# Weighting routed expert outputs at eviction, and fetching half of a token's rows by an adding gather

## The edit

The weight of each slot is computed on TensorE (three f16 parts of the weight, one sum per slot) and applied by ScalarE when it evicts a tile, so the stored rows are weighted. The third and fourth row of a token are gathered with an addition onto the first and the second. `at_pos` is made by four wide operations instead of 32, and the token number moves to a new tile, `at_token`.

```diff
-        y4 = place(BIG + 16384, "y4", [P, C, TOPK0, D])
+        y2 = place(BIG + 16384, "y2", [P, C, 2, D])
+        at_w = place(BIG + 49152, "at_w", [P, 3, CK, TILES0], F16)
...
# GpSimd, after all tiles are stored
-            for c in range(C):
-                for k in range(TOPK0):
+            def gathers(c, ks):
+
+                for k in ks:
+                    if k >= 2:
+                        pool.wait_ge(s_yg[c], 32)
                     q = c * TOPK0 + k
-                    nc.gpsimd.indirect_dma_start(out=y4[:, c, k, :], out_offset=None, in_=yd0.ap(),
-                                                 in_offset=bass.IndirectOffsetOnAxis(ap=slot4_i[:, q:q + 1], axis=0))\
-                        .then_inc(s_yg[c], 16)
+                    nc.gpsimd.indirect_dma_start(out=y2[:, c, k % 2, :], out_offset=None, in_=yd0.ap(),
+                                                 in_offset=bass.IndirectOffsetOnAxis(ap=slot4_i[:, q:q + 1], axis=0),
+                                                 compute_op=ALU.bypass if k < 2 else ALU.add).then_inc(s_yg[c], 16)
+
+            for p in range(B):
+                for ks in ((0, 1), (2, 3)):
+                    for c in range(p * CB, (p + 1) * CB):
+                        gathers(c, ks)
...
# ScalarE
-                nc.scalar.copy(y0[i % YBUF][:], ps[:, 6 + i % 2, 0:D]).then_inc(s_y0, 1)
+                if i == 0:
+                    act.wait_ge(s_wslot, 1)
+                nc.scalar.activation(y0[i % YBUF][:], ps[:, 6 + i % 2, 0:D], ACT.Copy,
+                                     scale=wslot[:, i:i + 1]).then_inc(s_y0, 1)
...
# VectorE
+            def weights_of_slots():
+
+                w = w4[:].rearrange("p c k -> p (c k)")
+                dve.wait_ge(s_kvmm, C)
+                step(nc.vector.tensor_copy(wpart[0][:], w))
+                step(nc.vector.tensor_tensor(wleft[:], w, wpart[0][:], ALU.subtract))
+                step(nc.vector.tensor_scalar(wpart[1][:], wleft[:], WSCALE, None, ALU.mult))
+                step(nc.vector.scalar_tensor_tensor(wleft[:], wleft[:], WSCALE, wpart[1][:], ALU.mult, ALU.subtract))
+                step(nc.vector.tensor_scalar(wpart[2][:], wleft[:], WSCALE, None, ALU.mult))
+                for i in range(3):
+                    nc.vector.tensor_tensor(at_w[:, i], at_tile[:], bc(wpart[i][:], TILES0), ALU.mult)\
+                        .then_inc(s_atc, 1)
+
+            def weights_out():
+
+                dve.wait_ge(s_src, 2)
+                hi, mid, lo = [ps[:, 7, i * TILES0:(i + 1) * TILES0] for i in range(3)]
+                step(nc.vector.tensor_copy(wslot[:], lo))
+                step(nc.vector.scalar_tensor_tensor(wslot[:], wslot[:], 1.0 / WSCALE, mid, ALU.mult, ALU.add))
+                nc.vector.scalar_tensor_tensor(wslot[:], wslot[:], 1.0 / WSCALE, hi, ALU.mult, ALU.add)\
+                    .then_inc(s_wslot, 1)
...
+                token = token_idx[:].unsqueeze(2).to_broadcast([P, C, TOPK0 * TILES0])
+                dve.wait_ge(s_dn, 2)
+                nc.vector.tensor_tensor(at_token[:].rearrange("p (c k) t -> p c (k t)", c=C),
+                                        at_tile[:].rearrange("p (c k) t -> p c (k t)", c=C), token, ALU.mult)
...
-            def sources_of_slots(c):
-
-                for q in range(c * TOPK0, (c + 1) * TOPK0):
-                    ins = nc.vector.tensor_scalar(at_pos[:, q, :], pos_idx[:], pos4[:, q:q + 1], token_idx[:, c:c + 1],
-                                                  ALU.is_equal, ALU.mult)
-                ins.then_inc(s_atc, 1)
+            def sources_of_slots(h):
+
+                q = slice(h * CK // 4, (h + 1) * CK // 4)
+                nc.vector.tensor_tensor(at_pos[:, q, :], pos_idx[:].unsqueeze(1).to_broadcast([P, CK // 4, P]),
+                                        bc(pos4[:, q], P), ALU.is_equal).then_inc(s_atc, 1)
...
# experts_out(c)
-                for k in range(TOPK0):
-                    ins = nc.vector.scalar_tensor_tensor(X[:, c, :], y4[:, c, k, :], w4[:, c, k:k + 1], X[:, c, :],
-                                                         ALU.mult, ALU.add)
-                    if k < TOPK0 - 1:
-                        step(ins)
-                ins.then_inc(s_moe, 1)
+                step(nc.vector.tensor_tensor(X[:, c, :], X[:, c, :], y2[:, c, 0, :], ALU.add))
+                nc.vector.tensor_tensor(X[:, c, :], X[:, c, :], y2[:, c, 1, :], ALU.add).then_inc(s_moe, 1)
...
             nc.vector.tensor_copy(src0_i[:], ps[:, 1, 0:TILES0]).then_inc(s_src0, 1)
+            weights_of_slots()
             experts_of_tiles(last_tile)
             combine(1)
+            weights_out()
...
# TensorE
-                    ins = nc.tensor.matmul(ps[:, 1, 0:TILES0], at_pos[:, q, :], at_tile[:, q, :],
+                    ins = nc.tensor.matmul(ps[:, 1, 0:TILES0], at_pos[:, q, :], at_token[:, q, :],
                                            start=q == 0, stop=q == CK - 1)
...
+            def slot_weights():
+
+                pe.wait_ge(s_atc, 7)
+                pe.wait_ge(s_ktc, C)
+                for q in range(CK):
+                    ins = nc.tensor.matmul(ps[:, 7, 0:3 * TILES0], at_pos[:, q, :], at_w[:, :, q, :],
+                                           start=q == 0, stop=q == CK - 1)
+                ins.then_inc(s_src, 1)
...
             pe.wait_ge(s_ktc, C)
+            slot_weights()
             tile0_turn(0)
             tile0_turn(1)
```

More of the change, by code:

```diff
@@ L60, in program @@
     XBUF, YBUF = 6, 4
+    WSCALE = 2048.0
     JOB, n = {}, 0
@@ L188, in program @@
         QCT = place(BIG + 45056, "QCT", [P, KC, T], BF16)
-        y4 = place(BIG + 16384, "y4", [P, C, TOPK0, D])
+        y2 = place(BIG + 16384, "y2", [P, C, 2, D])
+        at_w = place(BIG + 49152, "at_w", [P, 3, CK, TILES0], F16)
+        wpart = [place(BIG + 58176 + 64 * i, f"wpart{i}", [P, CK], F16) for i in range(3)]
+        wslot = place(BIG + 61440, "wslot", [P, TILES0])
+        wleft = tile4
         CXT = place(BIG + 49152, "CXT", [P, KC, T])
@@ L203, in program @@
         hF = [place(SM + 20480 + 2048 * i, f"hF{i}", [P, HALF]) for i in range(2)]
+        at_token = place(SM + 20480, "at_token", [P, CK, TILES0], F16)
         QT = place(SM + 24576, "QT", [P, HP, T], F16)
@@ L222, in program @@
         slot_of = place(LA, "slot_of", [P, C, TOPK0, E0])
-        before_end = place(LA, "before_end", [P, TILES0, E0])
+        before_end = place(BIG + 58368, "before_end", [P, TILES0, E0])
         at_tile = place(LA + 8192, "at_tile", [P, CK, TILES0], F16)
@@ L366, in program @@
         s_src0 = sem("s_src0")
+        s_wslot = sem("s_wslot")
         s_texp0 = sem("s_texp0")
@@ L1281, in _ @@
             last_tile = slots_of_tokens()
-            for c in range(C):
-                sources_of_slots(c)
+            for h in range(4):
+                sources_of_slots(h)
             top_weights()
@@ L1728, in sources @@
             def sources(c):
-                pe.wait_ge(s_atc, c + 1)
+                if c % CB == 0:
+                    pe.wait_ge(s_atc, c // CB + 1)
                 for q in range(c * TOPK0, (c + 1) * TOPK0):
-                    ins = nc.tensor.matmul(ps[:, 1, 0:TILES0], at_pos[:, q, :], at_tile[:, q, :],
+                    ins = nc.tensor.matmul(ps[:, 1, 0:TILES0], at_pos[:, q, :], at_token[:, q, :],
                                            start=q == 0, stop=q == CK - 1)
@@ L1799, in tile0_down @@
                     pe.wait_ge(s_y0, i - 1)
+                elif i:
+                    pe.wait_ge(s_wslot, 1)
                 nc.tensor.matmul(ps[:, 6 + i % 2, 0:D], h0T[i % 2][:], W0[:, e, 2, :], start=True, stop=True)\
```

## The computation

```python
x = x + jnp.tanh(g_xattn[0]) * _L0_xattn_ref(_layernorm(x), ctx_2048)
x = x + jnp.tanh(g_ffn[0]) * _L0_ffn_ref(_layernorm(x), ...)
x = x + jnp.tanh(g_xattn[1]) * _L1_xattn_ref(_layernorm(x), ctx_2048, ...)
x = x + jnp.tanh(g_ffn[1]) * _L1_ffn_ref(_layernorm(x), ...)

def _L0_ffn_ref(x, w_router, we1, we3, we2, ws1, ws3, ws2):
    probs = jax.nn.softmax(xt @ w_router, axis=-1)
    top_w, top_i = jax.lax.top_k(probs, 4)
    top_w = top_w / jnp.sum(top_w, axis=-1, keepdims=True)
    cw = jnp.zeros((T, E)).at[jnp.arange(T)[:, None], top_i].add(top_w)
    g = silu(einsum('td,edh->teh', xt, we1)) * einsum('td,edh->teh', xt, we3)
    moe_out = einsum('teh,ehd->td', g * cw[:, :, None], we2)
    shared = silu(xt @ ws1) * (xt @ ws3) @ ws2
    return shared / 5 + moe_out * 4 / 5
```

## Baseline

| What | Value |
|---|---|
| median of 3 runs | 518.48 us (518.13 to 523.1) |
| profiled execution: time, span | 518.28 us, 516.5 us |
| TensorE matmul busy | 390.5 us (76%) |
| VectorE busy | 297.0 us (57%) |
| ScalarE busy | 187.0 us (36%) |
| GpSimd busy | 173.2 us (34%) |
| gathers of rows for the tiles | 47, 962 ns each on GpSimd |
| gathers of expert outputs | 32, 977 ns each on GpSimd |
| eviction of `y0` | 47, 372 ns each on ScalarE |

### Profiler output for the unedited kernel

One profiled execution on the slowest core, in us unless ns is written; L12 is line 12 of the kernel. 1 busy time (PEld: TensorE's weight loads), 2 busy tenths in 40 slices (PEclk: granted clock), 3 DMA queues, 4 the chain that ended last, 5 costly groups with the idle time before them and its releaser, 6 DMA issues.

```text
span 516.5 us, 7305 instructions
## 1 busy us (share of the span) xinstructions
PE 390.5 (76%) x2252; PEld 266.6 (52%) x2252; DVE 297.0 (57%) x810; ACT 187.0 (36%) x376; POOL 173.2 (34%) x249
## 2 busy tenths in 40 slices
PE   2232699669988999822259788888788999999980
PEld 1221457458876888721125444444667555556660
DVE  3999458645566543798774487844876222222243
ACT  1761574614433342110529545556321121112110
POOL 9432453475544505774435202212014000000032
PEclk9955699869999999985557999999889999999995
DMA  7917810045545642332930300112702011111114
GB/s 230 309 54 208 256 56 2 0 103 164 164 129 152 118 122 83 104 102 64 413 123 1 127 38 2 32 32 90 236 11 94 9 48 53 42 42 41 32 54 130
DMA packets 46758, 52.54 MB, mean 102 GB/s; under 512 B 5017, under 2 KB 41633, under 8 KB 46722
## 3 DMA queue, kind: packets, MB, share of 16 engines
q1 hardware_dynamic: 42162, 39.62, 23.7%
q0 software_dynamic: 4560, 12.46, 9.5%
HBM read 38.83 MB, written 13.24 MB: 101 GB/s over the span
## 4 chain that ended last, share of the span: by engine, by line
PE 50%; DVE 27%; issue 7%; POOL 6%; DMA 5%; ACT 4%; POOLq 0%; DVEq 0%
PE ps L2045 10%; PE ps L1578 9%; PE ps L1784 8%; PE ps L2064 5%; DVE mx L1377 4%; PE ps L1800 4%; PE ps L1935 3%; PE ps L1593 2%; POOL y L647 2%; PE ps L1595 2%; PE ps L1594 2%; DVE X L1255 2%; DVE X L1233 1%; PE ps L1709 1%; ACT XN L713 1%
## 5 line engine op out<-in xcount | busy, mean ns | idle before, releaser
L638 POOL DMA_INDIRECT x<-tokens,src_i x47 | 45.2, 962 | 35.0 <-PE ps L1578 29.0
L2045 PE MATMUL ps<-WG,xtT 128*128 x120 | 56.4, 593 | 0.5 <-ACT xtT L955 0.5
L1784 PE MATMUL ps<-W,x0T 128*128 x188 | 50.0, 390 | 1.7 <-issue 1.7
L1377 DVE TENSOR_REDUCE mx<-ps 128x4 f32<-128x1024 f32 x32 | 38.6, 1220 | 19.3 <-PE ps L1892 19.2
L691 POOL DMA_INDIRECT XN<-expert_out,slot_i x8 | 7.9, 988 | 105.6 <-DMA expert_out<-yt 103.5
L1545 DVE TENSOR_TENSOR ht<-QC,ps 128x512 f32<-128x512 f32 x15 | 10.3, 687 | 54.1 <-ACT QC L964 54.1
L919 ACT ACTIVATE PT<-ps 128x1024 f32<-128x1024 f32 x32 | 32.7, 1026 | 22.6 <-PE ps L1914 22.5
L647 POOL DMA_INDIRECT y<-expert_out,slot_i x32 | 31.3, 977 | 27.0 <-DMA expert_out<-y 17.6
L1784 PEld LDWEIGHTS ps<-W,x0T 128*128 128x128 f32 x188 | 36.5, 196 | 7.0 <-issue 2.1
L1935 PE MATMUL ps<-PT,V 128*32 128x256 f32 x256 | 34.3, 387 | 2.4 <-DVE X L1420 1.2
L1314 DVE COPY h0T<-ps 128x128 f32<-128x128 f32 x47 | 13.7, 292 | 33.9 <-PE ps L1578 33.8
(11 more groups left out here) (312 smaller groups left out, 893.9 us busy)
## 6 DMA issues: line engine op xcount, KB each, us to landing
WG<-in_L_ffn_gate_up_proj SPq DMA_DIRECT2D x8, 1024.0 KB, 8.1
W<-in_L_ffn_we SPq DMA_DIRECT2D x48, 128.0 KB, 2.9
expert_out<-y SPq DMA_DIRECT2D x47, 128.0 KB, 1.9
WD<-in_L_ffn_down_proj SPq DMA_DIRECT2D x8, 512.0 KB, 8.3
dispatched<-QXT SPq DMA_DIRECT2D x1, 1920.0 KB, 8.1
xt<-dispatched SPq DMA_DIRECT2D x15, 128.0 KB, 2.2
expert_out<-yt SPq DMA_DIRECT2D x15, 128.0 KB, 1.7
CX<-in_ctx SPq DMA_DIRECT2D x1, 1024.0 KB, 5.6
```

The lines of the kernel that those rows point to most:

```text
L638: nc.gpsimd.indirect_dma_start(out=x0[i % XBUF][:], out_offset=None, in_=xn_d.ap(), in_offset=bass.IndirectOffsetOnAxis(ap=src0_i[:, i:i + ...
L1377: nc.vector.tensor_reduce(mx[:, c2, 4 * q:4 * q + 4].rearrange("p (i two) -> p two i", two=2), ps[:, bank:bank + 2, :].rearrange("p a (i m ...
L1784: ins = nc.tensor.matmul(ps[:, i % 2, 0:2 * P], x0T[i % 2][:, k, :], W0[:, e, k, :], start=(k == 0), stop=(k == KC - 1))
L2045: ins = nc.tensor.matmul(ps[:, 2 * (i % 2) + half, :], xtT[i % 2][:, k, :], WG[:, e, k, half * I1:(half + 1) * I1], start=(k == 0), stop=( ...
```

## Forecast, written ahead of the run

It took the path near its end to be bound by the lead-in to the 47 expert tiles and the fetch of their rows: 518.5 + 3 + 5 = 526.5 us, said as 527, range 520 to 534.

## On the chip

New time over old: 1.0238, so slower.

The changed kernel takes 531.66 us (median of four runs, 530.14 to 533.01), against 518.87 us before in the runs beside it: a ratio of 1.0238, with a 95% interval of 1.0199 to 1.0276. It is slower by about 12.8 us.

A forecast was written before the change was run, and what follows sets the result against it.

The forecast's parts named there:

- 518.5 + 3 + 5: Whole kernel: time before, plus 3 us for the lead-in, plus 5 us for the fetch; 526.5 us, said as 527.
- waits of 6.4 us: Fetch: adding gathers await their chunk's first two rows, about 1.6 us of stall per pair of chunks, 6.4 over four.
- A cost that it had put at nothing: Fetch: all 32 gathers issued by GpSimd were taken at 0.98 us, with no extra for adding ones.
- The fetch: Fetch of the rows after the expert tiles: 6.4 us of stalls less 1 us of combinations, with little slack: +5 us.
- landing of 4.08 us after issue: Fetch: each gather was said to land 4.08 us after issue, so adding gathers must wait.
- Fewer additions on VectorE: Combinations: 32 operations become 16, sparing 7.8 us of busy time, but only the final chunk's 1 us counts.
- The 1 us: Combinations: only the final chunk's saving counts, as the last chunk was said to be just awaited (0.37 us).
- Weights in the lead-in: Before the first tile copy: inserted steps start the tiles about 4 us later; an earlier full clock may return 1: +3 us.
- The three wide products: Lead-in, between the source copy and the first tile copy: three wide products were to take 5 us.
- its full clock sooner: Lead-in: TensorE, busy sooner with 32 new matmuls, may have its full clock sooner and give back 1 us.
- The one-hots: Lead-in on VectorE: four wide instead of 32 narrow gain 4.3 us, off the path, which buys nothing.
- 4.7 us had been worked out: Lead-in: four wide one-hots at 1.73 us per 1504 elements were to take about 4.7 us on VectorE.

## Afterwards

### Why the prediction was right in direction and range, and where its steps missed

The kernel became 12.8 us slower (531.66 against 518.87 us); 527 us had been forecast, in a range of 520 to 534. The main cause is the adding gather: on GpSimd it takes about 1.56 us where a plain one takes 0.95, and 16 of the 32 gathers on the path add. With 32 plain gathers and four additions a chunk put back on VectorE the kernel took 523.24 us, 8.4 us less. With the order, the waits and VectorE's work of the changed kernel, and only the addition taken out of the 16 gathers (they overwrite), it took 521.79 us, 9.9 us less.

That the direction came out right was in part luck. The forecast was 518.5 + 3 + 5: without the waits of 6.4 us that it gave to the fetch, which did not occur, the same terms give 520.5 us, within 1% of before. A cost that it had put at nothing took their place.

**The fetch, forecast at +5 us: right sign, wrong mechanism.** The prediction took all 32 gathers at the plain 0.98 us and had GpSimd wait 1.6 us in each pair of chunks for the first two rows. The trace shows one wait, 0.05 us above the usual gap. The step that failed was to find the cost of the fetch in waits and to price the adding gather like the plain one; its 16 additions lengthened the row of gathers from 39.8 to 48.8 us. The stall had been worked out from a landing of 4.08 us after issue, read off the chain. That was the longest of the 32: the median was 2.8 us from the start of a gather. Nor do 1.6 us follow from it: an adding gather comes three gathers after the row it waits for, so 3.84 us at 1.28 us each, and a landing of 4.08 us would hold it for 0.24. In the changed kernel the first adding gather, at 208.27 us, needed a plain one issued at 204.51, and went without a wait, so those rows had landed in under 3.8 us.

**Fewer additions on VectorE, forecast to be worth only the last chunk's 1 us and not 7.8: right in kind, somewhat low.** The busy time of the combinations fell from 15.4 to 8.4 us, and their wait for rows rose from 6.1 to 19.6 us. VectorE was waiting for GpSimd, so most of what it saved it waited. The 1 us rested on a misreading: the last chunk was not awaited before, as the last eight combinations ran in a row from 239.21 us, so two chunks' worth stood behind the last landing. With plain gathers throughout, the layer norm began 3.6 us after the last landing with four additions a chunk and 1.8 us after it with two (243.83 to 247.40 and 244.91 to 246.68 us), a gain of 1.8 us in the traces and 1.45 us by the medians (523.24 against 521.79 us, with ranges that overlap).

**Weights in the lead-in, forecast at +3 us: about right, as far as the runs can tell.** The operations inserted between the source copy and the first tile cost 4.7 us there. With plain gathers and narrow one-hots, where only the weights and the scaled eviction are left of the change, the kernel took 522.36 us against 518.54, so 3.8 us by the medians (interval 1.4 to 4.3). The traces show less in this stage: from the source copy to the first gather of expert outputs it is 95.3 us before, 97.5 in the changed kernel and 96.9 with plain gathers and narrow one-hots, so 1.5 to 2.2 us. The three wide products took 4.99 us, as forecast, and TensorE did have its full clock sooner: the first four tile matmuls took 1.13 us in the changed kernel and 2.07 us before. The eviction grew from 372 to 474 ns, which the prediction had left out; ScalarE waits 27 us for TensorE in that stretch, both before and after.

**The one-hots, forecast to buy nothing: right that nothing was gained, but they were not harmless.** They were taken for work off the path. VectorE's wide operations read two tensors in SBUF, and while they ran, four subtractions of GpSimd for the keys took 6.61 us and not 2.6. TensorE waited 2.06 us for them. In the profiled execution the granted clock then fell to 0.56 for 92 to 96 us and 0.59 for 96 to 100, and the sources came 4.3 us late. With plain gathers and the same wide one-hots the same hold of GpSimd was there (6.62 us), but the clock stayed at 1.00 from 88 to 100 us and the sources came 2 us late (103.47). With the wide one-hots and the addition taken out of the gathers, the hold was 6.62 us, the clock was 0.50 for 92 to 96 us, and the sources came at 105.35. TensorE's wait was 2.06 or 2.07 us in all three. So the hold was seen each time, and the fall of the clock in two of three; what decides it is not shown. The Trainium skill, "SBUF — State Buffer", section "Who interferes with whom", has the rule: a VectorE instruction with two SBUF inputs contends with a GpSimd instruction that reads SBUF. The traces of the wide form agree with it. The section also says that one with at most one SBUF input, outside the modes that use two ports, does not contend; whether the narrow form, with one tensor and a scalar per partition, was in such a mode no run shows, but with it the pairs took 1.32 and 1.31 us. Width and number of inputs changed together, so the runs do not separate them. The time gained by the narrow form was only 0.9 us by the medians, both with adding gathers (530.77 us, ranges overlapping) and with plain ones (522.36 against 523.24 us).

**The sum.** 8.4 us for the adding gathers (net of what VectorE saved), 0.9 for the wide one-hots and 3.8 for the weights are 13.1 us, the step from 518.54 to 531.66. This must add up, as each is the step from one kernel to the next, so it is no test of the parts. They are differences of medians, so the last digit means little.

**What stays open.** How much the wide one-hots and the weights cost apart from each other. In the profiled executions with adding gathers the narrow form brings the sources 4.2 us earlier and the time is 4.0 us less (529.00 against 533.01), but the medians of four runs are only 0.9 us apart. With plain gathers the first gather of expert outputs starts 4.2 us earlier (196.89 against 201.09), and only 1.6 us of it are left at the end (521.64 against 523.19). With plain gathers and narrow one-hots that first gather even starts within 0.1 us of the kernel before (196.81), and yet the execution is 3.4 us longer than its 518.28 us. The fetch itself is no longer than before (39.4 against 39.8 us), so this loss lies behind it, in stretches that no edit touched. One of them is the time put down to "issue" before the last eight gathers. In one profiled execution each it was 5.60 us before, 6.93 in the changed kernel, 5.57 with plain gathers and wide one-hots, 6.09 with the addition alone taken out, 5.55 with narrow one-hots alone and 7.67 with both. So it does not follow the one-hots. What moves it was not tested.

### What to carry to other kernels

Before moving an addition into a gather, ask which engine issues it and whether it is the one that the path waits for: here 0.6 us for each of 16 gathers on GpSimd bought VectorE time that it then spent waiting. Before making an operation off the path wide, and giving it a second tensor in SBUF with that, look at what GpSimd does meanwhile; its busy rows, not VectorE's, showed the hold. And price a new form of an instruction by a range until some row has it, even if only one argument differs.

### What the runs showed that was not expected

- An adding gather of 128 rows of 1 KB took 1.54 to 1.60 us on GpSimd, a plain one 0.95, and the queue carried 1536 more packets for 16 of them: 96 more each, for the same bytes. The rows of an adding gather also landed later: 3.73 us after its start for the last one, where the median of the plain gathers before was 2.8. The Trainium skill ("DMA: Bandwidth & Descriptors", section "SWDGE vs HWDGE vs iDMA") says that an accumulating DMA has to be issued from GpSimd, so by that page the adding gathers could not go to another engine; every one here was issued from GpSimd, and no run tried otherwise.
- Four wide f16 comparisons took 6.53 us, where 4.7 had been worked out from a wide operation during which GpSimd was idle. They ran beside GpSimd's subtractions and took 1.63 us each. The 32 narrow comparisons took 8.11 us once they no longer multiplied by the token number, and 10.73 us before with it.
- While the three wide products of the weights ran (102.75 to 107.7 us with narrow one-hots), gathers for the tiles took up to 1.78 us on GpSimd, and 0.94 or 0.95 us from 108.87 us on. GpSimd's timeline of the kernel with narrow one-hots alone:

```profile
102.04 1.19 POOL L645 DMA_INDIRECT x<-tokens,src_i  x1 [2.98 <-DVE src_i L1325]
103.53 1.78 POOL L645 DMA_INDIRECT x<-tokens,src_i  x1 [0.30 <-issue]
105.62 1.31 POOL L645 DMA_INDIRECT x<-tokens,src_i  x1 [0.30 <-issue]
```
